# One bias product a step and early weight splits for the recurrent experts; v tiles between the q and k halves in attention

## What was changed

The weights of all experts are loaded during the normalization ahead of the routing, and split in the routing stage, behind the work that the masks need. The bias shares of both choices are added into one record, so one bias product a step remains; it comes after the step's last output product, and one wide addition takes it. The scale of the bias goes with it. In attention the tiles that share the two banks come in the order q/k 0 to 3, v 0 to 3, q/k 4 to 7, one for each step, the first two in step 0.

```diff
+        self.wp, self.wo = expert_weights
+        self.raw = routing.sbuf("expert_weights", [P, EXPERTS, 2 * GD + D])
+        self.experts_in = [routing.sem(f"experts_in{e}") for e in range(EXPERTS)]
+        self.experts_hi = routing.sem("experts_hi")
...
+        for e in range(EXPERTS):
+            for name, at, width in (("Wi", 0, GD), ("Wh", GD, GD), ("Wo", 2 * GD, D)):
+                sp.dma_start(self.raw[:, e, at:at + width], self.d[name][e * P:(e + 1) * P, :]).then_inc(self.experts_in[e], 16)
         sp.wait_ge(self.later_in, 32)
+
+    def expert_high(self, act, e):
+        act.wait_ge(self.experts_in[e], 48)
+        for at, scale in ((0, WI_SCALE), (GD, WH_SCALE)):
+            self.nc.scalar.activation(self.wp[:, e, HI, at:at + GD], self.raw[:, e, at:at + GD], ACT.Copy, scale=scale)
+        self.nc.scalar.activation(self.wo[:, e, HI, :], self.raw[:, e, 2 * GD:], ACT.Copy, scale=WO_SCALE).then_inc(self.experts_hi, 1)
+
+    def expert_low(self, dve, e):
+        dve.wait_ge(self.experts_hi, e + 1)
+        for at, scale in ((0, WI_SCALE), (GD, WH_SCALE)):
+            self.nc.vector.scalar_tensor_tensor(self.wp[:, e, LO, at:at + GD], self.raw[:, e, at:at + GD], scale,
+                                                self.wp[:, e, HI, at:at + GD], ALU.mult, ALU.subtract)
+        self.nc.vector.scalar_tensor_tensor(self.wo[:, e, LO, :], self.raw[:, e, 2 * GD:], WO_SCALE, self.wo[:, e, HI, :],
+                                            ALU.mult, ALU.subtract)
...
-            sp.wait_ge(cleared, 1)
-            for t in range(CHUNKS):
-                for k in range(2):
-                    here = COLS * t + EXPERTS * k
-                    sp.dma_start(bias_rows[here:here + EXPERTS, k, t * D:(t + 1) * D], d["bo"]).then_inc(bias_in, 16)
+            load_bias_blocks(sp, bias_blocks, d["bo"], cleared, bias_in)
             sp.wait_ge(rows16_ready, 1)
             for t in range(CHUNKS):
                 sp.dma_start(mask_rows.rearrange("j (b c q) -> j b c q", b=SEQS, c=CHUNKS)[:, :, t, :],
                              rows16[COLS * t:COLS * t + 2 * EXPERTS, :, :]).then_inc(stored, 16)
+            sp.wait_ge(bias_in, 16 * CHUNKS)
             sp.wait_ge(stored, 16 * CHUNKS)
...
             A.preload_act_table(ACT.Exp)
+            for n in range(2):
+                gate.expert_high(act, n)
             act.wait_ge(gap_ready, 1)
             A.activation(e[:, :], e[:, :], ACT.Exp).then_inc(exp_ready, 1)
-            act.wait_ge(bias_in, 32 * CHUNKS)
-            A.activation(bias_blocks[:, :, :], bias_rows[:, :, :], ACT.Copy, scale=OUT_SCALE)
             act.wait_ge(rows_psum, 1)
-            A.activation(rows16[:, :, :], psR[:, :, :], ACT.Copy).then_inc(rows16_ready, 1)
-            A.activation(rows[:, :, :], psR[:, :, :], ACT.Copy)
+            A.activation(rows16[:, :, :], psR[:, 0, :, :], ACT.Copy).then_inc(rows16_ready, 1)
+            for n in range(2, EXPERTS):
+                gate.expert_high(act, n)
+            act.wait_ge(rows_psum, 2)
+            A.activation(rows[:, :, :], psR[:, 1, :, :], ACT.Copy)
 
         @block.tensor
         def _(pe):
-            pe.wait_ge(record_ready, 1)
-            for b in range(SEQS):
-                last = nc.tensor.transpose(psR[:, b, :], record[:, b * CHUNKS:(b + 1) * CHUNKS, :].rearrange("p c j -> p (c j)"), ident[:, :])
-            last.then_inc(rows_psum, 1)
+            for n in range(2):
+                pe.wait_ge(record_ready, n + 1)
+                for b in range(SEQS):
+                    last = nc.tensor.transpose(psR[:, n, b, :], record[:, n, b * CHUNKS:(b + 1) * CHUNKS, :].rearrange("p c j -> p (c j)"),
+                                               ident[:, :])
+                last.then_inc(rows_psum, 1)
...
-            V.memset(bias_rows[:, :, :], 0.0).then_inc(cleared, 1)
-            own(V.memset(record[:, :, 2 * EXPERTS:], 0.0))
+            V.memset(bias_blocks[:, :], 0.0).then_inc(cleared, 1)
+            own(V.memset(record[:, 0, :, 2 * EXPERTS:], 0.0))
+            own(V.memset(record[:, 1, :, EXPERTS:], 0.0))
...
+            own(V.tensor_tensor(first[:, :, :], first[:, :, :], wide(r1[:, :]), ALU.mult))
+            own.link(V.tensor_tensor(second[:, :, :], second[:, :, :], wide(e[:, :]), ALU.mult))
+            own.link(V.tensor_tensor(record[:, 1, :, 0:EXPERTS], first[:, :, :], second[:, :, :], ALU.add))
+            V.tensor_scalar(shares[:, :, :], record[:, 1, :, 0:EXPERTS], 1.0 / OUT_SCALE, None, ALU.mult).then_inc(record_ready, 1)
+            for n in range(EXPERTS):
+                gate.expert_low(dve, n)
...
-        OUTPUTS = EXPERTS + 2
-        bias_output = lambda s, k: s * OUTPUTS + k
-        unit_output = lambda u: step_of(u) * OUTPUTS + 2 + expert_of(u)
+        OUTPUTS = EXPERTS + 1
+        unit_output = lambda u: step_of(u) * OUTPUTS + expert_of(u)
+        bias_output = lambda s: s * OUTPUTS + EXPERTS
...
-            load_masks(0)
-            load_weights(0)
-            load_weights(1)
-            for u in range(1, UNITS):
+            for u in range(UNITS):
                 load_masks(u)
-                if u + 1 < EXPERTS:
-                    load_weights(u + 1)
...
             def output_bias(s):
-                for k in range(2):
-                    o = bias_output(s, k)
-                    if o >= 2:
-                        pe.wait_ge(out_added, o - 1)
-                    T.matmul(psY[:, o % 2, :], rows[:, s, :], bias_blocks[:, k, :], start=True, stop=True).then_inc(out_psum, 1)
+                o = bias_output(s)
+                pe.wait_ge(out_added, o - 1)
+                T.matmul(psY[:, o % 2, :], rows[:, s, :], bias_blocks[:, :], start=True, stop=True).then_inc(out_psum, 1)
 
             def output_product(u):
                 e, o = expert_of(u), unit_output(u)
                 pe.wait_ge(z_ready, u + 1)
-                pe.wait_ge(out_added, o - 1)
+                if o >= 2:
+                    pe.wait_ge(out_added, o - 1)
                 for c in range(CHUNKS):
                     last = split_products(T, psY[:, o % 2, c * D:(c + 1) * D], lambda part: z[:, u % 2, part, c * P:(c + 1) * P],
                                           lambda part: wo[:, e, part, :], True, True)
                 last.then_inc(out_psum, 1)
-
-            output_bias(0)
+                if e == EXPERTS - 1:
+                    output_bias(step_of(u))
+
             for u in range(UNITS + 2):
                 if u < UNITS:
-                    if u < EXPERTS:
-                        pe.wait_ge(weights_ready, u + 1)
-                    else:
+                    if u >= EXPERTS:
                         pe.wait_ge(hidden_lo, u - EXPERTS + 1)
                     pe.wait_ge(xm_ready, u + 1)
                     for g in order(u)[:2]:
...
-                    if u >= EXPERTS and expert_of(u) == 1:
-                        output_bias(step_of(u))
...
-            split_high(0)
             act.wait_ge(bias_in, 16)
             for u in range(UNITS):
-                if u + 1 < EXPERTS:
-                    split_high(u + 1)
                 gate(u, IN)
...
-            def add_output(o, share):
+            def add_output(o):
                 dve.wait_ge(out_psum, o + 1)
                 if o >= 1:
                     dve.wait_ge(out_added, o)
+                s, e = o // OUTPUTS, o % OUTPUTS
+                if o == bias_output(s):
+                    here = H[:, s * CHUNKS:(s + 1) * CHUNKS, :].rearrange("p c d -> p (c d)")
+                    V.tensor_tensor(here, psY[:, o % 2, :], here, ALU.add).then_inc(out_added, 1)
+                    return
                 for c in range(CHUNKS):
-                    t = o // OUTPUTS * CHUNKS + c
-                    last = V.scalar_tensor_tensor(H[:, t, :], psY[:, o % 2, c * D:(c + 1) * D], share(t), H[:, t, :], ALU.mult, ALU.add)
+                    t = s * CHUNKS + c
+                    last = V.scalar_tensor_tensor(H[:, t, :], psY[:, o % 2, c * D:(c + 1) * D], shares[:, t, e:e + 1], H[:, t, :],
+                                                  ALU.mult, ALU.add)
                 last.then_inc(out_added, 1)
 
-            def add_bias(s):
-                for k in range(2):
-                    add_output(bias_output(s, k), lambda t: weights[:, k, t:t + 1])
-
             def add_unit(u):
-                e = expert_of(u)
-                add_output(unit_output(u), lambda t: shares[:, t, e:e + 1])
-                if e == EXPERTS - 1 and u < UNITS - 1:
-                    add_bias(step_of(u) + 1)
-
-            add_bias(0)
+                add_output(unit_output(u))
+                if expert_of(u) == EXPERTS - 1:
+                    add_output(bias_output(step_of(u)))
+
             mask_input(0)
-            split_low(0)
             for u in range(UNITS + 1):
                 if u >= 1:
                     new_hidden(u - 1)
                 if u + 1 < UNITS:
                     mask_input(u + 1)
-                if u + 1 < EXPERTS:
```

(66 more changed lines are left out.)

## The program it belongs to

```python
# recurrent experts; mask picks the tokens of expert e as choice k (K = 2)
gates = xt @ Wi + h @ Wh + b
i_, f_, g_, o_ = jnp.split(gates, 4, axis=-1)
c = sigmoid(f_) * c + sigmoid(i_) * tanh(g_)
h = sigmoid(o_) * tanh(c)
y_e = h @ Wo + bo
out = einsum('ken,nk,keno->no', mask, rw, y)      # rw: softmax of the two top logits
...
# attention
q, k, v = x @ w_q, x @ w_k, x @ w_v               # 8 heads of 64
s = q @ k.T / 8
attn = softmax(s) @ v
x = x + attn @ w_out + b_out
```

## The kernel as it stood

| | us |
|---|---|
| median of 3 runs | 1706.97 |
| profiled execution, its own time | 1706.45 |
| its span | 1704.7 |
| PE busy | 1414.7 |
| DVE busy | 1337.2 |
| ACT busy | 1018.0 |
| first gate product of the recurrent stage | 210.09 |
| last addition of that stage starts | 930.26 |
| first exponential of attention | 1009.24 |

### Profiler output for the unedited kernel

How to read it: one execution, slowest core, us unless ns; L and a number is a source line. 1 busy time by engine, 2 the same in 40 slices (tenths; PEclk the granted TensorE clock), 3 DMA queues, 4 the chain that set the end, 5 groups by cost and what they waited for, 6 DMA issues and landing times. The chain is left out here.

```text
span 1704.7 us, 30383 instructions
## 1 busy us (share of the span) xinstructions
PE 1414.7 (83%) x10964; PEld 780.5 (46%) x10964; DVE 1337.2 (78%) x2230; ACT 1018.0 (60%) x1339; POOL 458.0 (27%) x375
## 2 busy tenths in 40 slices
PE   0476368999999999999996488888888887669998
PEld 0332223444444444444443224555554554437776
DVE  8876589888988888888888577876786763548888
ACT  2210476555655565555554438888887887538886
POOL 7253100000000000000000527877777878200000
PEclk9998599999999999999998669999999998569999
DMA  3000141111110110111000232332133200100000
GB/s 90 14 0 1 59 115 30 25 24 20 26 22 23 26 25 19 26 25 21 24 13 1 54 70 54 75 76 57 23 74 77 65 12 2 51 1 8 12 15 17
DMA packets 64467, 58.51 MB, mean 34 GB/s; under 512 B 10352, under 2 KB 60368, under 8 KB 64336
## 3 DMA queue, kind: packets, MB, share of 16 engines
q1 hardware_dynamic: 63312, 54.66, 13.6%
q0 software_dynamic: 1024, 2.10, 0.5%
HBM read 29.27 MB, written 2.23 MB: 18 GB/s over the span
## 5 line engine op out<-in xcount | busy, mean ns | idle before, releaser
L878 ACT ACTIVATE lstm_gates<-lstm_ps,lstm_bias 128x1024 f32<-128x1024 f32 x248 | 275.1, 1112 | 267.4 <-PE lstm_ps L821 264.1
L816 PE MATMUL lstm_ps<-lstm_masked_x,lstm_weight_parts 128*128 128x512 f16 x1488 | 366.9, 385 | 22.4 <-DVE lstm_output_weight_parts L913 21.2
L1318 POOL TENSOR_TENSOR att_prob_parts<-att_prob,att_prob_parts 128x512 f16<-128x512 f32 x256 | 304.5, 1195 | 134.0 <-ACT att_prob_parts L1303 131.7
L821 PE MATMUL lstm_ps<-lstm_hidden_parts,lstm_weight_parts 128*128 128x512 f16 x1344 | 326.6, 379 | 0.0
L497 POOL TENSOR_TENSOR norm_parts<-norm_norm,norm_parts 128x512 f16<-128x512 f32 x24 | 28.1, 1176 | 831.1 <-DVE norm_norm L482 815.8
L1302 ACT ACTIVATE att_prob<-att_psS,att_prob_gain 128x512 f32<-128x512 f32 x256 | 183.8, 718 | 84.9 <-PE att_psS L1172 80.5
L816 PEld LDWEIGHTS lstm_ps<-lstm_masked_x,lstm_weight_parts 128*128 128x128 f16 x1488 | 144.0, 99 | 194.0 <-DVE lstm_output_weight_parts L913 25.5
L821 PEld LDWEIGHTS lstm_ps<-lstm_hidden_parts,lstm_weight_parts 128*128 128x128 f16 x1344 | 131.5, 98 | 158.6 <-issue 0.2
L1303 ACT ACTIVATE att_prob_parts<-att_psS,att_prob_gain 128x512 f16<-128x512 f32 x256 | 184.0, 719 | 0.0
L1364 DVE TENSOR_REDUCE att_max<-att_psM 128x1 f32<-128x512 f32 x256 | 163.1, 685 | 14.5 <-PE att_psM L1202 13.3
L1243 PEld LDWEIGHTS att_psV<-att_v_ones,att_prob_parts 128*128 128x128 f16 x3072 | 126.3, 99 | 89.6 <-POOL att_prob_parts L1318 41.5
(11 more groups left out here) (264 smaller groups left out, 2187.0 us busy)
## 6 DMA issues: line engine op xcount, KB each, us to landing
lstm_mask<-mask_rows SPq DMA_DIRECT2D x128, 128.0 KB, 3.9
att_q_twice<-att_qk SPq DMA_DIRECT2D x64, 128.0 KB, 2.3
att_k_parts<-att_qk SPq DMA_DIRECT2D x64, 128.0 KB, 2.4
att_q_lo_shift<-att_qk SPq DMA_DIRECT2D x32, 128.0 KB, 2.4
att_k_hi_ones<-att_qk SPq DMA_DIRECT2D x32, 128.0 KB, 2.3
lstm_weights<-in_Wi SPq DMA_DIRECT2D x8, 256.0 KB
lstm_weights<-in_Wh SPq DMA_DIRECT2D x8, 256.0 KB
routing_w<-in_we SPq DMA_DIRECT2D x16, 128.0 KB, 2.6
```

Of the source, the lines that this page charges most:

```text
L816: last = T.matmul(ps[:, (n - 1) % BANKS, k, :], wp[:, e, a, g * D:(g + 1) * D], xm[:, u % 2, k, b, :], start=x == 0, stop=first and x == 2)
L821: last = T.matmul(ps[:, (n - 1) % BANKS, k, :], wp[:, e, a, GD + g * D:GD + (g + 1) * D], hp[:, e, k, b, :], start=False, stop=x == 2)
L878: A.activation(gates[:, g, :, :], ps[:, (n - 1) % BANKS, :, :], ACT.Tanh if g == CELL else ACT.Sigmoid, bias=bias[:, at:at + 1], scale=1.0 ...
L1318: nc.gpsimd.tensor_tensor(pp[:, n % 4, LO, :], prob[:, n % 4, :], pp[:, n % 4, HI, :], ALU.subtract).then_inc(p_lo, 1)
```

## A guess before measuring

The prediction took TensorE to bound the recurrent experts and ScalarE to be nearly full in attention. Recurrent stage about -27 us and attention -15 us gave -42 us, to 1665 us; range 1648 to 1682 us.

## Timing with the edit

Change in run time: -1.1%.

The changed kernel takes 1689.38 us (median of 4 runs, 1686.06 to 1690.76) against 1706.87 us (4 runs): the ratio is 0.9891, with a 95% interval from 0.9872 to 0.991. It is faster by 17.5 us; 42 us had been forecast. The profiled execution has a span of 1687.5 us, 17.2 us less than the 1704.7 us before.

What follows compares the result with a forecast made beforehand.

Steps and rivals of the forecast that it cites:

- Step starts in the recurrent stage: Recurrent stage: each of seven later steps loses a 1.98 us wait and a 0.96 us bias product, 20.6 us gained.
- The extra product after the last step: End of the recurrent stage: the bias product after the last step adds about 1.5 us.
- First step and stage start: Recurrent stage: removing low splits from the DVE-paced first step gains 10.5 us; splits behind routing delay the first gate 3 us.
- The whole stage: Recurrent stage: -20.6 + 1.5 - 10.5 + 3, about -27 us.
- Attention: Attention: v between the q and k halves recovers 2.2 us of ScalarE's hole in each of seven batches, 15 us.
- this collision: Attention: v tiles meet two low output splits, 5 us more stall a batch; with stage delay 15 us, 1715 us; slower 0.04.
- The catching up: Attention: DVE catches up during the second q/k half, where ScalarE copies, before the maxima; 2.2 us a batch.

## Review

### Why the prediction was wrong, and where it was right

The direction was right and the size was not: 1665 us with 1648 to 1682 was forecast, 1689.4 us was measured. The terms of its sum, one by one:

**Step starts in the recurrent stage: right in mechanism, slightly small.** It said that each of seven step starts loses a wait of 1.98 us and a product of 0.96 us, 20.6 us together. From the last new cell of the first step to that of the stage the traces differ by 27.65 - 4.4 = 23.2 us, 3.3 us for each, and no wait for a bank is left at any of the seven starts. This is the main cause of the measured gain: with the single bias product alone the kernel took 1688.4 us, 18.9 us less than before. The extra product after the last step was taken as 1.5 us; the stage's end, from the last new cell to the next stage, grew from 11.91 to 13.27 us, 1.4 us.

**First step and stage start: right in mechanism, the gain a little large.** It said that the first step is paced by DVE and loses 1.5 us a unit, 10.5 us, and that eight splits behind the routing delay the first gate by 3 us. The seven units between the first and last new cell took 51.9 us instead of 59.8, a gain of 7.9 us (1.1 us a unit), and the first gate came 3.6 us later. With the single bias product and the old attention order in both kernels, the early weights were worth 3.65 us in the runs (1688.4 against 1684.7 us, with runs that just overlap) and 5.1 us by the start of the next stage in the traces.

The whole stage was forecast at -27 us and came at -26.3 us.

**Attention: this step failed.** A batch is one sequence, 32 steps. The prediction said that with v between the halves of q and k DVE would catch up in the second half, and that 2.2 us of the time in which ScalarE stands still behind the v tiles would come back in each of seven batches, 15 us. Its sum had nothing for what the v tiles would meet at their new place. Instead attention grew by 8.4 us in the traces, and with its order alone put back the kernel was 4.6 us faster than the changed one (1684.7 against 1689.4 us, each run of the one below each of the other). The old hole did shrink, from 2.75 to 0.60 us in the third batch. But a larger one opened ahead of the fifth q/k tile: ScalarE stood still there for 3.11 us and, one tile later, for 1.50 us in that batch, up to 4.76 us in another, and its waits for the tiles that share the two banks rose from 15.8 to 41.0 us.

The main cause of this loss is the low split of the attention outputs: GpSimd makes the high float16 part of an output, and DVE subtracts it from the output for the low part. DVE runs its work in order. Two of the four low splits of a batch now fall among the v tiles. The first waits 1.44 us for GpSimd's high split and then takes 1.62 us, the second takes 1.67 us; a v tile takes 1.37 us by itself, and there is one in every step, while ScalarE needs only 1.14 us a step there (4.56 us for four). Among q/k tiles, where DVE's share is 0.69 us and a step takes ScalarE 1.62 us, the same splits had found more room before. That they turn the new order into a loss is shown by leaving them out in both orders: with v between the halves the kernel then took 1651.4 us, with v behind them 1658.1 us, so the order that was 4.6 us slower becomes 6.7 us faster. Over steps 0 to 14 of the six middle batches the new order was 5.3 us longer than the old one with the splits (185.5 against 180.2 us, the rest of the change in both) and 0.3 us longer without them (156.1 against 155.8). They are not the whole hole: steps 7 to 10, which hold the fifth to eighth q/k tile, took 11.5 us a batch with the splits and 8.4 us without them, where ScalarE needs 6.5 us; some 2 us stay with the v tiles. Moving the splits out of the v steps brought 4.5 us (1684.8 us), no more than the old order: steps 7 to 10 of the six batches fell by 23.4 us, and steps 11 to 14, in which DVE takes the maxima, rose by 15.8 us. Spreading the first two tiles over two steps did not help (1691.6 us).

The prediction had named this collision as the way to a slower kernel, at 5 us a batch and with little chance. It cost 0.7 to 1.2 us a batch in all (4.6 us by the runs, 8.4 us by the traces, over seven), and the 2.2 us hoped for did not come. Its figure of 1715 us for that way is the forecast with 35 and 15 us added, which keeps the 15 us that attention was to gain; with that gain left out its own terms give about 1730 us. The error of judgement was to read the hole behind the v tiles as room in ScalarE's order. It belonged to a region that DVE fills: from step 3 to 14 of the third batch the kernel before took 23.11 us, and DVE was busy for 18.7 of them and waited for GpSimd in part of the rest. An order that leaves this work and its waits in place moves the hole. The catching up itself was real but small: without the low splits the new order was 5.3 us shorter over steps 0 to 16 of the six batches (170.3 against 175.6 us), 0.9 us a batch and not 2.2, all of it in steps 15 and 16, where maxima are made.

A low split takes 0.69 us where GpSimd idles, and 1.63 us where it starts 0.07 us after an operation of GpSimd. The Trainium skill, in "SBUF — State Buffer", section "Who interferes with whom", says that a VectorE instruction with two inputs in SBUF contends with a GpSimd instruction that reads SBUF. The Trainium skill says on the same page, section "SBUF: two separate sides", that whichever of the two starts first has the shared ports for the whole instruction. The traces agree: with 1.08 us left of GpSimd's operation a low split took 1.62 or 1.63 us, with 0.94 us left 1.49 us, and with 0.20 us left 0.74 us, each time the rest of GpSimd's operation and 0.54 or 0.55 us more. The kernel before had the same median of 1.63 us over its 32 low splits; the sum had no term for what this does to the v tiles.

Outside these, attention's first exponential came 1.2 us later after the end of the recurrent stage than before, and the part behind attention was 0.5 us shorter; neither was forecast or examined. Together: -26.3 + 1.2 + 8.4 - 0.5 = -17.2 us.

### What to carry to other kernels

A hole on the full engine is worth its length only if the engine that it waits for has idle time nearby; add that engine's work over the whole region, with its waits inside, before pricing a reordering. In an engine's order, look not only at what a moved task costs but at which waiting instruction it now stands behind. Small float32 bias products at a loop's start cost more by the bank wait around them (1.98 us) than by the product (0.96 us).

### What the runs showed that was not expected

- Four low splits a batch, 32 in all, cost 38.0 us in one order and 26.6 us in the other, measured by leaving them out. Their instructions take 0.68 us at least and 1.62 us in the median. Without them the granted clock stayed at 1.00 in steps 3 to 16 of the six middle batches in both orders; with them it fell in two to six of the six, by kernel.
- A v tile's two operations of DVE, which read PSUM, took 0.68 and 0.69 us beside the same activity of GpSimd; only the operation with two inputs in SBUF was stretched.
- At the start of the fourth batch TensorE stood still for 2.96 us in the changed kernel (2.84 before), put down to no other engine ("issue"), and the score product after it took 0.63 us instead of 0.38, at a granted clock of 0.50. Steps 0 to 2 took 10.06 us there and 9.52 us in the sixth batch, against 6.8 us in the third, the fifth and the seventh. The cause wasn't tried.
- Attention with the same order and the same low splits took 426.8, 428.9 and 430.8 us in three traces. In them steps 11 to 14 took 9.07 us in a batch at a granted clock of 1.00 and 10.2 to 10.9 us in one where it averaged 0.77 to 0.87; two, four and five of the six middle batches were of the second kind. Why one batch falls and another doesn't is open.
